# The opening of a transformer layer: modulation in half-width pieces, four weight matrices in column blocks, phase coefficients moved out

### What is the reference?

```python
mod = (_silu(L0_c) @ L0_wmod).reshape(8, 6, 1, -1)
sa, ca, ga, sb, cb, gb = (mod[:, i] for i in range(6))
ga = (2 * (ga >= 0) - 1) * jnp.maximum(jnp.abs(ga), 0.25)   # gb likewise
h = _layernorm(x) * (1 + ca) + sa
x = x + ga * (silu(h @ W_G) * groupnorm(retention(h @ Wq, h @ Wk, h @ Wv)) @ W_O)
h = _layernorm(x) * (1 + cb) + sb
hidden = h @ W1 + b1
phase = jnp.cos(theta) * w_real + jnp.sin(theta) * w_imag
q = hidden + phase * w_imag * jnp.sin(theta + hidden * 0.1) * 0.1
x = x + gb * (jax.nn.relu(q) @ W2 + b2)
```

### Which lines change?

The first third of wmod comes in 16 pieces of 512 KB through six buffers, the eight for sa and then the eight for ca. The constants go out from ScalarE's queue, in two sets with a semaphore each, and VectorE no longer waits for them before the sum. GpSimd loads two tiles of X at first and two more behind Wq. It issues the weights once piece 11 has landed; the phase coefficients are cut into 12 pieces that stand in groups 2 to 4, and the Sin goes to group 4. On the host Wq to Wg are laid out in column blocks: four DMAs of 1 MB each, and a wait for each block of Wq and Wk and each half of Wv and Wg. The transposes of the first group stand ahead of the column sums, in two PSUM banks, and ScalarE and VectorE evacuate one half each. The ring starts when all of Wg is in, not Wv; its items 0 to 7 are used at steps 4 to 7 of group 1, and the matmul for ga stands at step 8 and writes the retention's banks.

```diff
             e.dma_start(ccol[:, :], c_h).then_inc(*m.up("c_in", step=16))
-            for dk in range(3):
-                e.dma_start(wms[dk][:, :], wm_h[dk * 128:(dk + 1) * 128, 0:2048]
-                            ).then_inc(*m.up(f"wms{dk}_in", dk, 16))
-            for dst, src in [(id_bf, "id_bf"), (ones_f, "ones_f"), (qtab, "qtab"), (mtab, "mtab"),
-                             (gkcol, "gkcol")]:
-                e.dma_start(dst[:, :], cst_h[src]).then_inc(*m.up("const_in", step=16))
-            for dst, src in [(b1c, b1_h), (qp["th"], th_h), (qp["wr"], wr_h), (qp["wi"], wi_h)]:
-                e.dma_start(dst[:, :], src).then_inc(*m.up("vec_in", step=16))
-            for dk in range(3, 8):
-                e.wait_ge(*m.at("acc_sc", dk - 3))
-                e.dma_start(wms[dk % 3][:, :], wm_h[dk * 128:(dk + 1) * 128, 0:2048]
-                            ).then_inc(*m.up(f"wms{dk % 3}_in", dk, 16))
-
-            e.wait_ge(*m.at("acc_sc", 7))
-            e.wait_ge(*m.at("wv_in"))
+            for i in range(16):
+                if i >= 6:
+                    e.wait_ge(*m.at("acc_sc", i - 6))
+                e.dma_start(wms[i % 6][:, :], wm_h[(i % 8) * 128:(i % 8 + 1) * 128,
+                                                   (i // 8) * 1024:(i // 8 + 1) * 1024]
+                            ).then_inc(*m.up(f"wms{i % 6}_in", i, 16))
+
+            e.wait_ge(*m.at("acc_sc", 15))
+            e.wait_ge(*m.at("wg1_in"))
...
-            def phase_coefficients():
+            def phase_piece(k):
...
             e.memset(neghalf[:, :], -0.5).then_inc(*m.up("pool_const"))
-            for i in range(4):
-                x_in(i)
+            x_in(0)
+            x_in(1)
             e.wait_ge(*m.at("pool_const"))
             ln_rstd("ln1", 0)
-            phase_coefficients()
-            e.wait_ge(*m.at("wms2_in", 5))
+            e.wait_ge(*m.at("wms5_in", 11))
             for nm in ("wq", "wk", "wv", "wg"):
-                if nm == "wv":
-                    e.wait_ge(*m.at("wq_in"))
+                if nm == "wk":
+                    x_in(2)
+                    x_in(3)
+                elif nm == "wv":
+                    e.wait_ge(*m.at("wq3_in"))
                 elif nm == "wg":
-                    e.wait_ge(*m.at("wk_in"))
-                for dk in range(8):
-                    e.dma_start(wbf[nm][:, dk * 1024:(dk + 1) * 1024],
-                                W_h[nm][dk * 128:(dk + 1) * 128, :]
-                                ).then_inc(*m.up(nm + "_in", step=16))
+                    e.wait_ge(*m.at("wk3_in"))
+                for b in range(4):
+                    part = b if nm in ("wq", "wk") else b // 2
+                    e.dma_start(wbf[nm][:, b * 2048:(b + 1) * 2048],
+                                W_h[nm][b * 128:(b + 1) * 128, :]
+                                ).then_inc(*m.up(f"{nm}{part}_in", step=16))
             x_in(4)
             x_in(5)
             for g in range(NG):
                 for s in range(20):
+                    if 2 <= g <= 4 and s in (4, 8, 10, 16):
+                        phase_piece((g - 2) * 4 + (4, 8, 10, 16).index(s))
-                if j == 0:
-                    if g == 0:
-                        e.wait_ge(*m.at(nm + "_in"))
-                    if nm == "wq":
-                        e.wait_ge(*m.at("hT", ("ln1", g, 1)))
+                if g == 0:
+                    e.wait_ge(*m.at(f"{nm}{j}_in"))
+                if j == 0 and nm == "wq":
+                    e.wait_ge(*m.at("hT", ("ln1", g, 0)))
+                    e.wait_ge(*m.at("hT", ("ln1", g, 1)) if g else m.at("hT0_high"))
...
                         mm = e.matmul(b[:, hh * 256:(hh + 1) * 256],
-                                      wbf[nm][:, dk * 1024 + h * 128:dk * 1024 + (h + 1) * 128],
+                                      wbf[nm][:, j * 2048 + dk * 256 + hh * 128:
+                                              j * 2048 + dk * 256 + (hh + 1) * 128],
...
-                if g == 0 and j == 0:
-                    e.wait_ge(*m.at(nm + "_in"))
+                if g == 0 and j < 2:
+                    e.wait_ge(*m.at(f"{nm}{hf}_in"))
...
             e.wait_ge(*m.at("const_in"))
+            ln_transposes("ln1", 0, 0, trb)
+            ln_transposes("ln1", 0, 1, ret0_b)
             e.wait_ge(*m.at("acc_sc", 7))
-            columns(acc_sc, score[0], "sc_cols_mm")
-            ln_transposes("ln1", 0, 0)
-            e.wait_ge(*m.at("hT", ("ln1", 0, 0)))
-            ln_transposes("ln1", 0, 1)
+            columns(acc_sc, score[0], range(0, 8), "sa_cols_mm")
+            e.wait_ge(*m.at("acc_sc", 15))
+            columns(acc_sc, score[0], range(8, 16), "sc_cols_mm")
...
-                    elif s == 5 and g == 1:
+                    elif s == 8 and g == 1:
                         e.wait_ge(*m.at("ring_used", 7))
                         for hf in range(2):
-                            e.wait_ge(*m.at("state", (c0 - 1, hf)))
-                            e.matmul(score[hf][:, :], ones_f[:, :], acc_ga[:, hf * 512:(hf + 1) * 512],
+                            e.wait_ge(*m.at("retn", (c0 - 1, hf)))
+                            e.matmul(ret[hf][:, :], ones_f[:, :], acc_ga[:, hf * 512:(hf + 1) * 512],
                                      start=True, stop=True).then_inc(*m.up("ga_mm", hf))
...
-                        if g == 1:
-                            e.wait_ge(*m.at("ga_half", 1))
-                        elif g == 5:
...
                     elif s == 11:
+                        if g == 1:
+                            e.wait_ge(*m.at("ga_half", 1))
                         retention(c0)
...
+            for dst, src in [(id_bf, "id_bf"), (ones_f, "ones_f")]:
+                e.dma_start(dst[:, :], cst_h[src]).then_inc(*m.up("const_in", step=16))
             e.wait_ge(*m.at("c_in"))
             e.activation(silu[:, :], ccol[:, :], AF.Silu).then_inc(*m.up("silu"))
-            e.wait_ge(*m.at("phase_arg"))
-            e.activation(qp["sc"][:, :], qp["arg"][:, :], AF.Sin).then_inc(*m.up("phase_sin"))
-            e.wait_ge(*m.at("const_in"))
+            for dst, src in [(qtab, "qtab"), (mtab, "mtab"), (gkcol, "gkcol")]:
+                e.dma_start(dst[:, :], cst_h[src]).then_inc(*m.up("tab_in", step=16))
+            for dst, src in [(b1c, b1_h), (qp["th"], th_h), (qp["wr"], wr_h), (qp["wi"], wi_h)]:
+                e.dma_start(dst[:, :], src).then_inc(*m.up("vec_in", step=16))
             hT("ln1", 0, 0)
-            hT("ln1", 0, 1)
+            e.wait_ge(*m.at("tab_in"))
...
+                    if g == 4 and s == 16:
+                        e.wait_ge(*m.at("phase_arg"))
+                        e.activation(qp["sc"][:, :], qp["arg"][:, :], AF.Sin
+                                     ).then_inc(*m.up("phase_sin"))
...
-                elif c == 0:
-                    e.wait_ge(*m.at("phase_done"))
...
-            e.wait_ge(*m.at("const_in"))
             e.wait_ge(*m.at("silu"))
-            for dk in range(8):
-                if dk == 1:
+            for i in range(16):
+                if i == 3:
                     ln_stats("ln1", 0, 0)
                     ln_stats("ln1", 0, 1)
                     ln_aggregate("ln1", 0)
-                elif dk == 3:
+                elif i == 9:
                     ln_apply("ln1", 0)
-                e.wait_ge(*m.at(f"wms{dk % 3}_in", dk))
-                if dk:
-                    e.wait_ge(*m.at("acc_sc", dk - 1))
-                accumulate(acc_sc[:, :], wms[dk % 3][:, :], dk, ("acc_sc", dk))
+                e.wait_ge(*m.at(f"wms{i % 6}_in", i))
+                if i % 8:
+                    e.wait_ge(*m.at("acc_sc", i - 1))
+                accumulate(acc_sc[:, (i // 8) * 1024:(i // 8 + 1) * 1024], wms[i % 6][:, :], i % 8,
+                           ("acc_sc", i))
             e.wait_ge(*m.at("sc_cols_mm"))
             e.tensor_copy(sa_c[:, :], score[0][:, 0:8])
             e.tensor_scalar(ca_c[:, :], score[0][:, 8:16], 1.0, None, ALU.add
                             ).then_inc(*m.up("sc_cols"))
+            e.wait_ge(*m.at("sc_cols"))
+            e.wait_ge(*m.at("tr_mm", ("ln1", 0, 1)))
+            for dk in range(4, 8):
+                mm = e.tensor_scalar(h1[0][:, dk * 256:(dk + 1) * 256],
+                                     ret0_b[:, (dk - 4) * 256:(dk - 3) * 256], ca_c[:, dk:dk + 1],
+                                     sa_c[:, dk:dk + 1], ALU.mult, ALU.add)
+            mm.then_inc(*m.up("hT0_high"))
+            e.wait_ge(*m.at("tab_in"))
...
                     if g == 1:
-                        if s < 4:
-                            ring_item(2 * s)
-                            ring_item(2 * s + 1)
-                        elif s == 6:
-                            ga_clamp(score[0], 0)
-                            ga_clamp(score[1], 1)
-                            e.wait_ge(*m.at("ga_half", 1))
-                        elif 8 <= s < 16:
-                            ring_item(s)
```

(112 more changed lines are left out.)

### What did one profiled run look like?

The page is one execution under the profiler, slowest core; times in us unless marked ns, Lnnn a source line. Parts: engine busy times, 40 slices in busy tenths (PEclk is TensorE's granted clock), DMA queues, the critical chain, the costliest instruction groups (busy, mean ns, idle before and its releaser), DMA issues.

```text
span 952.5 us, 17717 instructions; the slowest of 8 cores (944.9 to 952.5 us)
## 1 busy us (share of the span) xinstructions
PE 807.0 (85%) x5846; PEld 550.5 (58%) x5936; DVE 539.8 (57%) x1332; ACT 307.7 (32%) x663; POOL 272.1 (29%) x339
## 2 busy tenths in 40 slices
PE   0033655989999999999978999999999999999996
PEld 0032424556767575767546666666666666666663
DVE  0710237879779746575634564745647465574655
ACT  0010222334463515353413333243423434333221
POOL 1774221132232303335820040502305031050510
PEclk9999979899999989999998999999999999999998
DMA  8609965445353102527994010100001000010001
GB/s 205 220 1 155 176 134 138 135 126 178 78 146 111 24 1 36 99 45 110 166 173 85 1 45 2 45 2 14 32 2 45 2 23 24 1 45 1 34 13 44
DMA packets 29320, 69.47 MB, mean 73 GB/s; under 512 B 4144, under 2 KB 4272, under 8 KB 28208
## 3 DMA queue, kind: packets, MB, share of 16 engines
q0 software_dynamic: 16128, 29.37, 19.7%
q1 hardware_dynamic: 13104, 38.98, 12.7%
HBM read 89.30 MB, written 8.39 MB: 103 GB/s over the span
## 4 chain that ended last, share of the span: by engine, by line
PE 76%; DMA 8%; DVE 6%; POOL 5%; issue 3%; ACT 1%; SPq 1%; DVEq 0%; POOLq 0%; ACTq 0%
PE dense L637 23%; PE ret L656 11%; PE score L656 11%; PE dense L442 10%; PE dense L429 9%; PE dense L455 6%; DMA wg_bf<-L_attn_W_G 3%; DMA wk_bf<-L_attn_Wk 2%; DMA gkcol_sb<-gkcol 2%; PE trb L467 1%; DVE osb L1064 1%; POOL qp_t L268 1%; DVE retn L936 1%; PE ret L500 1%; PE ret L504 1%
## 5 line engine op out<-in xcount | busy, mean ns | idle before, releaser
L637 PE MATMUL dense<-h,w1q 128*128 128x256 bf16 x2048 | 265.9, 273 | 7.6 <-DVE tb L1045 7.6
L637 PEld LDWEIGHTS dense<-h,w1q 128*128 128x128 bf16 x2048 | 200.1, 98 | 81.8 <-issue 8.1
L796 ACT ACTIVATE sinb<-dense,betac 128x256 bf16<-128x256 f32 x256 | 121.6, 475 | 305.6 <-PE dense L637 297.3
L1045 DVE SCALAR_TENSOR_TENSOR tb<-sinb,acol,dense 128x256 f32<-128x256 bf16 x256 | 122.0, 476 | 168.6 <-ACT sinb L796 168.5
L656 PE MATMUL score<-w2q,actb 128*128 128x512 bf16 x477 | 146.1, 379 | 10.2 <-DVE osb L1064 6.3
L656 PE MATMUL ret<-w2q,actb 128*128 128x512 bf16 x489 | 147.7, 380 | 1.2
L1051 DVE TENSOR_SCALAR actb<-tb,b1c 128x256 bf16<-128x256 f32 x256 | 111.1, 434 | 28.2 <-DVE tb L1045 0.9
L409 POOL TENSOR_TENSOR osb<-osb,gbb 128x512 f32<-128x512 f32 x28 | 35.5, 1267 | 308.4 <-DVE osb L1064 306.3
L656 PEld LDWEIGHTS ret<-w2q,actb 128*128 128x128 bf16 x512 | 50.2, 98 | 59.4 <-issue 0.6
L429 PE MATMUL dense<-h,wq_bf 128*128 128x256 bf16 x512 | 60.9, 281 | 18.9 <-DMA wq_bf<-L_attn_Wq 18.3
L442 PE MATMUL dense<-wg_bf,h 128*128 128x512 bf16 x248 | 62.0, 390 | 11.9 <-DMA wg_bf<-L_attn_W_G 11.5
(11 more groups left out here) (114 smaller groups left out, 904.4 us busy)
## 6 DMA issues: line engine op xcount, KB each, us to landing
ring<-L_wmod SPq DMA_DIRECT2D x32, 512.0 KB, 5.4
wms<-L_wmod SPq DMA_DIRECT2D x8, 1024.0 KB, 7.3
w1q<-L_ffn_W POOLq DMA_DIRECT2D x32, 256.0 KB, 10.5
w2q<-L_ffn_W POOLq DMA_DIRECT2D x32, 256.0 KB, 18.3
OUT<-osb SPq DMA_DIRECT2D x32, 256.0 KB, 2.0
xbf<-L_attn_X POOLq DMA_DIRECT2D x16, 256.0 KB, 5.9
ring<-L_attn_W_O SPq DMA_DIRECT2D x8, 512.0 KB, 4.5
wq_bf<-L_attn_Wq POOLq DMA_DIRECT2D x8, 256.0 KB, 10.4
```

The source lines that it names most:

```text
L637: mm = e.matmul(b[:, 0:256], w1q[f // 8][:, dk * 1024 + (f % 8) * 128: dk * 1024 + (f % 8 + 1) * 128], h2[tau % 2][:, dk * 256:(dk + 1) * ...
L796: e.activation(sinb[:, (n % 4) * 256:(n % 4 + 1) * 256], bank("t", n)[:, 0:256], AF.Sin, bias=betac[:, f:f + 1], scale=0.1).then_inc(*m.up ...
L1045: e.scalar_tensor_tensor(t_, sinb[:, (n % 4) * 256:(n % 4 + 1) * 256], acol[:, f:f + 1], bank("t", n)[:, 0:256], ALU.mult, ALU.add).then_i ...
```

### How long did it take before?

| what | before |
|---|---|
| measured time, median of 3 (range) | 952.93 us (952.24 to 955.46) |
| the profiled execution's own time | 954.01 us |
| its span, slowest core (all cores) | 952.5 us (944.9 to 952.5) |
| PE busy | 807.0 us (85%) |
| DVE, ACT, POOL busy | 539.8 (57%), 307.7 (32%), 272.1 us (29%) |
| granted TensorE clock, by core | 0.974 to 0.977 of full speed |
| share of the chain that ended last | PE 76%, DMA 8%, DVE 6%, POOL 5% |

### What was expected?

Transfers were taken to bound the kernel where the change acts, with weights issued late behind GpSimd's phase coefficients. 952.9 us less 33 for earlier weights plus 2 given back made 922 us, 80% range 914 to 932.

### Faster or slower?

The edit saved 3.8% of the run time.

The changed kernel took 919.79 us (median of five) beside 953.3 us before. Without the executions in which cores of one die were granted a lower clock (two of five after, one of five before), it lies between 913.99 and 919.79 us with a median of 917.64, and the ratio to the kernel before is 0.9619, 95% interval 0.9575 to 0.9663, or some 36 us less. The profiled executions agree: the span of the slowest core went from 952.5 to 916.1 us, 36.4 us less.

What follows compares the result with a forecast made beforehand.

Steps and rivals of the forecast that it cites:

- the transfers bound the opening: Where the change acts, transfers bound the kernel; from 50 to 66 us the DMA engines move next to nothing.
- the landing of the twelfth of the 16 pieces of modulation: Before the weights' issue: piece 11 lands at about 35 us and lets Wq go out 34 us earlier.
- 63.9 us for the load: Wq to Wg: 2 MB modulation and 1 MB X offset the held-back ring; load stays 63.9 us, Wg at about 99.
- the start of q: Path through h: sum ends at about 50 us, q can start near 57 us and is not what waits.
- 2 us for the coefficients among GpSimd's roots: Groups 2 to 4: coefficient pieces stand before GpSimd's roots and give back perhaps 2 us.
- The rival on this path: Busy groups: 12 pieces at some 3 us delay root and retention, 36 us lost, near 956 us; slower given 0.03.
- the two waits of group 1: Group 1: waits for ga, 9.2 us, and W_O, 3.1 us, stay about as they are.
- The predicted sum: Whole kernel: 33 us gained by the earlier Wg, 2 us given back, 952.9 to 922 us.

### Why was the prediction right?

The main cause: the weights went out 32.6 us earlier (36.25 instead of 68.86 us), 27.4 us of it because GpSimd no longer worked through the phase coefficients before it issued them; the first matmul that needs all of Wg, the gate's, follows these transfers, and it came 37.8 us earlier. With the coefficients moved and nothing else changed, the kernel took 927.09 us (ratio 0.9738 to the kernel before, 25 us less); with everything changed but the coefficients put back, it took 941.74 us instead of about 917. Another 5.2 us is the load of the four matrices itself (58.7 us instead of 63.9), because the ring now waits for Wg, which is worth more than the X tiles add: with the ring alone released by Wv again, the load took 65.3 us and the kernel 923.6. The last 5.2 us, by which Wq goes out earlier than with the coefficients moved alone, no run took by itself.

Point by point:

- The prediction said that the transfers bound the opening and that the DMA engines stood idle from 50 to 66 us. Right: the DMA share of that stretch went from 0.00 to 1.04, and the start of the gate matmul that is released last moved by 37.8 us while the span fell by 36.4.
- It put the landing of the twelfth of the 16 pieces of modulation, which lets Wq go, at 35 us; the weights went out at 36.25. Right within 1.3 us. Moving the coefficients alone brings Wq to 41.49 us. The other 5.2 us go with VectorE's earlier start: in the kernel with the coefficients moved alone it waits for the constants until 24.77 us, the three buffers are full by then, and the DMA engines stand almost still from 24 to 28 us (the rows below); in the changed kernel it starts at 7.73 us and they don't. That points to the wait for the constants rather than to the size of the pieces, but the constants, the pieces, the six buffers and the two X tiles fewer were not taken apart.
- It took 63.9 us for the load, unchanged, on the ground that 2 MB of modulation and 1 MB of X add what the ring takes away. This term was mis-sized by 5.2 us: the load took 58.7. X cost 2.7 us (Wk 15.8 us instead of 13.1). The modulation cost almost nothing, because only 0.58 MB of it, and not 2 MB, was left when Wq went out, and 0.53 MB of that had moved by 38.5 us, when none of Wq's bytes had; with none left, Wq took 18.7 us instead of 18.8. The ring was worth more than both: Wg took 20.1 us before and 11.9 without the ring beside it, and 18.3 when the ring alone was released by Wv again. So Wg came at 94.9 us and not at 99.
- The Trainium skill, in "DMA: Bandwidth & Descriptors", section "Issuing engines are not separate DMA queues", says that transfers issued by different engines run on the same 16 DMA engines and interleave. The trace agrees: the ring goes out on SyncE's queue and Wg on GpSimd's, and with 2 MB of the one beside it the other took 6.4 us longer.
- Wv and Wg, 4.19 MB of float32 each, took 11.5 to 12.7 us in all kernels where no ring ran beside them, or 330 to 365 GB/s (worked out). The GB/s column of the views shows 170 to 174 there, since it counts what is written, half as many bytes in bf16. The same page of the Trainium skill, section "Specifications", gives about 358 GB/s from HBM for each core; by that figure four matrices would take 46.9 us, an estimate. The trace comes out near it, but whether HBM or the DMA engines, busy with a share of 1.04, set the pace here no run tells. At 12 us a matrix the four would take 48 us; the other 10.7 of the 58.7 us are Wq (18.8 us, see the last section) and the X tiles ahead of Wk.
- It put the start of q, which needs the first h, at 57 us, and held that h is not what the kernel waits for. The conclusion is right, the time was not: q started at 49.43 us, on h and not on Wq, 7.6 us earlier than said, since the sum was ready at 43.3 us and not at 50. It made no difference; nor did it when every product waited for its whole matrix and q started at 53.64 us (917.61 us).
- It allowed 2 us for the coefficients among GpSimd's roots in groups 2 to 4. The term was nothing: with the coefficients moved alone, the stretch from the gate's matmul to the end took 819.8 us (926.7 less 106.87), as before (952.5 less 132.75). Behind the pieces each root of these groups still waits for VectorE's statistics, for 0.68 to 5.10 us (one in the rows below), and TensorE is busy 265.77 us of the 271 from 163 to 434 us, before 265.15 of the corresponding 270. The rival on this path, 36 us lost, needed the roots to wait for the pieces, and none did.
- It kept the two waits of group 1 as they were, 9.2 us for ga and 3.1 for W_O. They became 7.8 and 7.2 us, 2.7 us more in sum; yet from the gate to the first matmul that waits for W_O it is 65.8 us (94.93 to 160.76), before 65.6 (132.75 to 198.33), and 65.7 with the old order of that group and the coefficients moved. The new order of that group neither gives nor takes anything that shows.

VectorE's first step of the sum and the DMA engines from 24 to 28 us, first with the coefficients moved alone, then in the changed kernel (the three last columns of the stretches are granted clock, DMA share and GB/s):

```profile
24.77 1.28 DVE L853 TENSOR_SCALAR acc_sc<-wms,silu 128x2048 f32<-128x2048 f32 x1 [24.77 <-DMA gkcol_sb<-gkcol]
...
24.00:28.00 4.00, 0.00 (x0) 0.00 (x0) 3.23 (x5) 0.00 (x0) 0.00 (x0) 1.00 0.10 16
```

```profile
7.73 0.75 DVE L858 TENSOR_SCALAR acc_sc<-wms,silu 128x1024 f32<-128x1024 f32 x1 [7.73 <-DMA wms<-L_wmod]
...
24.00:28.00 4.00, 0.00 (x0) 0.00 (x0) 3.32 (x3) 0.00 (x0) 0.20 (x1) 1.00 0.93 288
```

GpSimd's timeline in group 2 of the changed kernel: the first instruction of each of two pieces, then the group norm's root (line 304), with its idle time and what ended it:

```profile
190.45 0.73 POOL L265 TENSOR_SCALAR qp_t<-qp_bt 128x64 f32<-128x64 f32 x1
...
192.95 1.28 POOL L265 TENSOR_SCALAR qp_t<-qp_bt 128x64 f32<-128x64 f32 x1 [0.16 <-POOL qp_bt L270]
...
196.50 0.24 POOL L304 TENSOR_SCALAR grs<-gmv 128x8 f32<-128x8 f32 x1 [0.74 <-DVE gmv L938]
```

The root is released by VectorE's statistics, 0.74 us after GpSimd has finished its pieces. The margin is small, but it is there. The two stretches of groups 2 to 4, changed and before (the second column is the length, the third TensorE's busy time):

```profile
163.00:434.00 271.00, 265.77 (x2111) 183.19 (x2134) 188.68 (x570) 116.44 (x254) 118.09 (x169) 0.98 0.44 89
...
200.00:470.00 270.00, 265.15 (x2109) 183.04 (x2133) 188.27 (x569) 116.29 (x253) 93.60 (x117) 0.98 0.42 90
```

The predicted sum was 33 us less 2. Measured are 37.8 us at the gate and 36.4 at the end. The load came 5.2 us shorter than put and the coefficients cost nothing instead of 2 us; against that Wq went out 1.3 us later than put, and 1.4 us are lost between the gate and the end, for which no run shows a cause. Nearly all of the error points one way, to more gain than put, so the hit is not owed to errors that cancel: the mechanism was right, and the size of the load term was not.

### What carries over to other kernels?

Look for a stretch in which the DMA engines stand idle while something later waits for a transfer, and ask what the engine that issues it was doing: here some 26 us were lost to the place of the issue in GpSimd's program, and not to bandwidth. Once the transfers run without a gap, the order among them counts: hold back what is needed later (the ring, 6.4 us). Finer waits in front of the last matrix gave nothing here, since its arrival set the end. A term "what one transfer adds, another takes away" needs both sides measured, and the first thing to measure is how many bytes are really left at that moment: here 0.58 MB stood where 2 MB had been put.

### What did the runs show of the hardware?

The first matrix of a burst from GpSimd's queue took 18.1 to 20.1 us from issue to arrival in the six kernels, and the same amount of data behind it 11.5 to 13.2 us where no X tiles or ring items shared the time. The stretches behind the issue of Wq at 60.60 us, with no other large transfer under way (the kernel with the coefficients put back):

```profile
core 1: us, PE busy (x) PEld busy (x) DVE busy (x) ACT busy (x) POOL busy (x), PEclk, DMA share, GB/s
60.60:62.60 2.00, 0.00 (x0) 0.00 (x0) 0.00 (x0) 0.00 (x0) 2.00 (x4) 1.00 0.00 0
...
64.60:79.33 14.73, 8.38 (x52) 5.93 (x53) 2.08 (x3) 0.00 (x0) 1.43 (x4) 1.00 1.04 152
79.33:94.75 15.42, 10.68 (x66) 7.61 (x65) 3.35 (x7) 1.79 (x3) 2.12 (x4) 0.67 1.04 170
```

Nothing moves for 2 us; then the DMA engines are fully busy but write 152 GB/s, where it is 170 later; and by the arrival of all of Wq they have written 2.48 MB, of which Wq is 2.10 in bf16, so part of what stands behind it in the queue came with it. In the kernel before it is the same: nothing for 2.1 us, then 151 GB/s, and 171 later. Why the rate is lower at first these runs do not tell. Beside this start, half a MB of modulation added nothing that shows; 0.82 and 1.61 MB went with 1.0 to 1.4 us more.
